# Transposing gathered expert rows by DMA from ScalarE's queue, one tile ahead, in place of TensorE and a VectorE copy

### What does this kernel compute?

```python
# N = 4096 tokens, D = 256, F = 1024, E = 8 experts, top 2 per token
x = x + _L0_gnn_ref(_layernorm(x), adj)
flat = _layernorm(x)
gates = softmax(flat @ router_w + router_b)
top_vals, top_idx = top_k(gates, 2)          # normalised, laid out as comb[t, e]
hidden = relu(einsum('td,edf->etf', flat, w1) + b1[:, None, :])
eout = einsum('etf,efd->etd', hidden, w2) + b2[:, None, :]
x = x + einsum('te,etd->td', comb, eout)
```

### What does the change do?

The transposes into PSUM, their PSUM tile, the float16 identity and VectorE's copy are gone. ScalarE issues, ahead of the hidden work of tile s, two DMA transposes (one for each 128 rows of tile s+1) from the gathered rows in SBUF into one of two SBUF buffers; TensorE waits for them by one semaphore for each buffer. GpSimd's gather waits for the transposes that read its buffer last, not for TensorE.

```diff
@@ -245,13 +244,12 @@
         x_g = sb("x_gathered", [P, 2, 2, XROW // 2], U32)
         g_idx = sb("g_idx", [P, 2, 2], U32)
         s_idx = sb("s_idx", [P, 2, 2], U32)
-        x_t = sb("x_t", [P, 2, DC, TT], F16)
+        x_t = sb("x_t", [P, 2, 2 * DC, TT], F16)
         tile_gate = sb("tile_gate", [P, 2, 2], F32)
         h_f = sb("h_f", [P, FC, TT], F32)
         h_hl = sb("h_hl", [P, 2, 2, FC, TT], F16)
         y1 = sb("y1", [P, 2, D], F32)
         y = sb("y", [P, 2, 2, D], F32)
-        xt_ps = ps("xt_ps", [P, 2, DC, TT], F16)
         h_ps = ps("h_ps", [P, FC, TT], F32)
         y_ps = ps("y_ps", [P, 2, 2, D], F32)
 
...
@@ -269,7 +267,7 @@
         w_resident = sem("w_resident_experts")
         idx_copied = sem("idx_copied")
         gathered = [sem("gathered0"), sem("gathered1")]
-        x_turned, x_t_ready, gate_copied = sem("x_turned"), sem("x_t_ready"), sem("gate_copied")
+        x_t_ready, gate_copied = [sem("x_t_ready0"), sem("x_t_ready1")], sem("gate_copied")
         product1, relu_ready, h_hi_ready, h_lo_ready = sem("product1"), sem("relu_ready"), sem("h_hi_ready"), sem("h_lo_ready")
         product2, y1_ready, y_ready = sem("product2"), sem("y1_ready"), sem("y_ready")
         s_idx_copied, scattered = sem("s_idx_copied"), sem("scattered")
...
@@ -481,24 +479,16 @@
         def tile_e(eng, s):
             return eng.value_load(tile_expert[0:1, bass.ds(s, 1)], min_val=0, max_val=E - 1)
 
+        def both_halves(s, u):
+            return (s // 2 + 1) * 32 if is_static(s) else (s - u) * 16 + 32
+
         def pe_experts(pe):
             pe.wait_ge(routed, 1)
-
-            def turn(s, u):
-
-                wait(pe, gathered[u], (s // 2 + 1) * 32 if is_static(s) else (s - u) * 16 + 32)
-                wait(pe, x_t_ready, s)
-                for hl in range(2):
-                    for c in range(DC):
-                        for half in range(2):
-                            m = nc.tensor.transpose(xt_ps[:, hl, c, half * P:(half + 1) * P],
-                                                    x_g[:, u, half, :].bitcast(F16)[:, hl * D + c * P:hl * D + (c + 1) * P], ident16[:])
-                m.then_inc(x_turned, 1)
 
             def first_product(s, u):
                 e = tile_e(pe, s)
                 pe.wait_ge(w_resident, e + 1)
-                pe.wait_ge(x_t_ready, s + 1)
+                pe.wait_ge(x_t_ready[u], both_halves(s, u))
                 for f in range(FC):
                     if f % 2 == 0:
                         wait(pe, relu_ready, (s - 1) * FC + f + 2)
...
@@ -508,7 +498,7 @@
                         for c in range(DC):
                             m = nc.tensor.matmul(o, w_res[:, bass.ds(e, 1), 0, wh, c * F + f * P:c * F + (f + 1) * P
                                                           ].rearrange("p o f -> p (o f)"),
-                                                 x_t[:, xh, c, :], start=(n == 0), stop=(n == 3 * DC - 1))
+                                                 x_t[:, u, xh * DC + c, :], start=(n == 0), stop=(n == 3 * DC - 1))
                             n += 1
                     if f % 2 == 1:
                         m.then_inc(product1, 1)
...
@@ -528,8 +518,6 @@
                 m.then_inc(product2, 1)
 
             def step(s, u, has):
-                with has(s):
-                    turn(s, u)
                 if not is_static(s) or s >= 2:
                     with has(s - 2):
                         second_product(s - 2, u)
...
@@ -543,6 +531,16 @@
 
         def act_experts(act):
             act.wait_ge(routed, 1)
+
+            def turn(s, u):
+
+                act.wait_ge(gathered[u], both_halves(s, u))
+                act.sem_inc(act_waited, 1)
+                for half in range(2):
+                    act.dma_start_transpose(x_t[:, u, :, half * P:(half + 1) * P],
+                                            x_g[:, u, half, :].bitcast(F16)[:, 0:2 * D]).then_inc(x_t_ready[u], 16)
+
+            turn(0, 0)
             act.wait_ge(scaled, 1)
 
             def hidden(s, u):
...
@@ -562,6 +560,9 @@
                         nc.scalar.activation(h_hl[:, u, 0, fs, :], h_f[:, fs, :], ACT.Copy).then_inc(h_hi_ready, 1)
 
             def step(s, u, has):
+                if not is_static(s) or s + 1 < EXPERT_TILES:
+                    with has(s + 1):
+                        turn(s + 1, 1 - u)
                 with has(s):
                     hidden(s, u)
 
...
@@ -587,15 +588,12 @@
 
             def take_rows(s, u, has):
 
-                with has(s):
-                    dve.wait_ge(x_turned, s + 1)
-                    flat4 = lambda a: a.rearrange("p h c t -> p (h c t)")
-                    nc.vector.tensor_copy(flat4(x_t[:]), flat4(xt_ps[:])).then_inc(x_t_ready, 1)
                 if not is_static(s) or s >= 2:
                     with has(s - 2):
                         combine(s - 2, u)
                 with has(s):
                     e = tile_e(dve, s)
+                    dve.wait_ge(gathered[u], both_halves(s, u))
                     wait(dve, y_ready, s - 1)
                     nc.vector.tensor_copy(tile_gate[:, u, :].rearrange("p (h o) -> p h o", o=1),
                                           x_g[:, u, :, :].bitcast(F32)[:, :, bass.ds(e + D, 1)]).then_inc(gate_copied, 1)
...
@@ -631,7 +629,7 @@
 
             def gather(s, u):
                 wait_apart(pool, gate_copied, s - 1)
-                wait_apart(pool, x_turned, s - 1)
+                wait_apart(pool, x_t_ready[u], both_halves(s, u) - 32)
                 nc.gpsimd.tensor_copy(g_idx[:, u, :], gather_idx[:, bass.ds(s, 1), :].rearrange("p o h -> p (o h)")
                                       ).then_inc(idx_copied, 1)
                 wait_apart(pool, idx_copied, s + 1)
...
```

More of the change, by code:

```diff
@@ L80, in gnn_moe_kernel @@
         ident = sb("ident", [P, P], F32)
-        ident16 = sb("ident16", [P, P], F16)
         w_norm = sb("w_norm", [P, 2, E], F32)
@@ L161, in gnn_moe_kernel @@
         constants_set = sem("constants_set")
-        pool_waited = sem("pool_waited")
+        pool_waited, act_waited = sem("pool_waited"), sem("act_waited")
         ln_moments, ln_sdev, ln_scale, ln_scale_r, ln_chain = (
@@ L764, in numbers @@
                                ).then_inc(constants_set, 1)
-            pool.wait_ge(ident_set, 2)
-            nc.gpsimd.tensor_copy(ident16[:], ident[:]).then_inc(constants_set, 1)
             numbers(lanes[:], [[1, P]], 0, 0)
@@ L776, in _ @@
             nc.gpsimd.memset(ones_row[:], 1.0).then_inc(constants_set, 1)
-            pool.wait_ge(constants_set, 10)
+            pool.wait_ge(constants_set, 9)
             nc.gpsimd.affine_select(out=earlier[:], in_=ones_b[:], compare_op=ALU.is_gt, fill=0.0, base=0,
@@ L1244, in _ @@
             nc.tensor.transpose(ep_ps[:, 0:E * FC], b1_rows[:], ident[0:E * FC, 0:E * FC]).then_inc(b1_turned, 1)
-            pe.wait_ge(constants_set, 11)
+            pe.wait_ge(constants_set, 10)
             pe.wait_ge(b1_squared, 3)
```

### What did one profiled run look like?

One profiled execution on the slowest core, in us unless ns is written; L12 is line 12 of the kernel. 1 busy time (PEld: TensorE's weight loads), 2 busy tenths in 40 slices (PEclk: granted clock), 3 DMA queues, 4 the chain that ended last, 5 costly groups with the idle time before them and its releaser, 6 DMA issues.

```text
span 1009.1 us, 23378 instructions
## 1 busy us (share of the span) xinstructions
PE 914.1 (91%) x7205; PEld 819.7 (81%) x7206; DVE 672.2 (67%) x1210; ACT 614.1 (61%) x1057; POOL 549.6 (54%) x465
## 2 busy tenths in 40 slices
PE   0599999999999999999995259999999999999994
PEld 0479898989998999998995148898998899899883
DVE  6878898888888889888888934344344444444431
ACT  5677677776777867777754125554564565565450
POOL 3445567565575655765534543555555555465553
PEclk9999999999999999999997559999999999999997
DMA  6654765556756557565336737333233233233222
GB/s 221 286 213 164 271 238 229 216 186 255 268 205 232 189 228 281 203 248 195 130 100 236 263 114 262 67 51 53 42 52 53 43 48 52 48 47 53 49 37 31
DMA packets 56522, 155.44 MB, mean 154 GB/s; under 512 B 9696, under 2 KB 43808, under 8 KB 48160
## 3 DMA queue, kind: packets, MB, share of 16 engines
q1 hardware_dynamic: 32944, 127.28, 34.1%
q0 software_dynamic: 13824, 19.18, 12.1%
q10 hardware_dynamic: 9712, 8.44, 2.5%
HBM read 119.88 MB, written 35.00 MB: 153 GB/s over the span
## 4 chain that ended last, share of the span: by engine, by line
PE 86%; DVE 6%; issue 3%; ACT 2%; DMA 2%; POOL 1%; SPq 0%; POOLq 0%; ACTq 0%; DVEq 0%
PE acc_ps L1268 22%; PE h_ps L509 19%; PE y_ps L524 18%; PE acc_ps L1273 12%; PE tr_ps L1253 11%; PE xt_ps L494 2%; PE lg_ps L1297 1%; DMA adj_tiles<-in_adj_dram 1%; DVE adj_tiles L1068 1%; DVE half_hot L406 1%; PE ep_ps L1288 1%; ACT mask L863 1%; POOL half_val L477 1%; PE ep_ps L1304 1%; ACT inc_hi L874 0%
## 5 line engine op out<-in xcount | busy, mean ns | idle before, releaser
L1268 PE MATMUL acc_ps<-cur,inc_hi 128*128 128x512 f32 x1024 | 371.9, 400 | 2.6 <-DVE inc_lo L1083 2.6
L1273 PE MATMUL acc_ps<-cur,inc_lo 128*128 128x256 f32 x1024 | 291.9, 290 | 6.2 <-DVE inc_lo L1083 6.2
L555 ACT ACTIVATE h_f<-h_ps,b_scaled,relu_scale 128x256 f32<-128x256 f32 x288 | 142.5, 560 | 185.8 <-PE h_ps L509 185.2
L1268 PEld LDWEIGHTS acc_ps<-cur,inc_hi 128*128 128x128 f32 x1024 | 194.6, 190 | 41.1 <-DVE inc_lo L1083 3.0
L1068 DVE SCALAR_TENSOR_TENSOR adj_tiles<-mask,rinv,adj_tiles 128x1024 f32<-128x1024 bf16 x128 | 204.6, 1599 | 0.0
L1273 PEld LDWEIGHTS acc_ps<-cur,inc_lo 128*128 128x128 f32 x1024 | 195.7, 191 | 8.0 <-DVE inc_lo L1083 6.7
L509 PE MATMUL h_ps<-x_t,w_resident 128*128 128x256 f16 x1728 | 196.8, 274 | 1.9 <-DVE x_t L593 1.0
L1083 DVE TENSOR_TENSOR inc_lo<-tr_ps,inc_hi 128x1024 fp32r<-128x1024 f32 x128 | 156.1, 1219 | 63.5 <-ACT inc_hi L874 63.4
L524 PE MATMUL y_ps<-w_resident,h_hl 128*128 x1728 | 194.4, 273 | 0.5 <-DVE h_hl L607 0.5
L607 DVE TENSOR_TENSOR h_hl<-h_f,h_hl 128x1024 f16<-128x1024 f32 x72 | 88.1, 1225 | 157.1 <-ACT h_hl L562 157.1
L650 POOL DMA_INDIRECT out_dram<-y,s_idx x72 | 115.6, 1605 | 136.6 <-DVE y L585 120.4
(11 more groups left out here) (137 smaller groups left out, 712.5 us busy)
## 6 DMA issues: line engine op xcount, KB each, us to landing
adj_tiles<-in_adj_dram SPq DMA_DIRECT2D x32, 2048.0 KB, 7.7
w_in<-in_L_ffn_w_dram SPq DMA_DIRECT2D x16, 1024.0 KB, 8.0
split_weights<-w_parts SPq DMA_DIRECT2D x16, 1024.0 KB, 5.9
w_resident<-split_weights SPq DMA_DIRECT2D x8, 2048.0 KB, 9.7
x_in<-in_x_dram SPq DMA_DIRECT2D x8, 512.0 KB, 5.4
x_res<-in_x_dram SPq DMA_DIRECT2D x32, 128.0 KB, 7.5
out_dram<-x ACTq DMA_DIRECT2D x32, 128.0 KB, 1.7
expert_inputs<-xhl ACTq DMA_DIRECT2D x32, 128.0 KB, 1.8
```

Of the source, the lines that this page charges most:

```text
L555: nc.scalar.activation(h_f[:, f, :], h_ps[:, f, :], ACT.Relu, bias=b1s[:, bass.ds(e, 1), f], scale=ch[:, bass.ds(e, 1)]).then_inc(relu_rea ...
L1268: return nc.tensor.matmul(acc, inc_hi[:, g % 2, j * P:(j + 1) * P], cur[:, jc, :, :].rearrange("p h d -> p (h d)"), start=(jc == 0), stop= ...
L1273: return nc.tensor.matmul(acc[:, 0:D], inc_lo[:, g % 2, j * P:(j + 1) * P], cur[:, jc, 0, :], start=False, stop=False)
```

### How long did it take before?

| | before |
|---|---|
| median of 3 executions | 1012.21 us (1010.78 to 1013.0) |
| the profiled execution's own time | 1010.86 us |
| its span in the profile | 1009.1 us |
| TensorE (PE) busy | 914.1 us, 91% |
| VectorE (DVE) busy | 672.2 us, 67% |
| ScalarE (ACT) busy | 614.1 us, 61% |
| GpSimd (POOL) busy | 549.6 us, 54% |
| first product, L509 | 196.8 us, x1728 |
| second product, L524 | 194.4 us, x1728 |
| gathers, L639 | x72 (two for each of 36 tiles) |

### What was expected?

The prediction took TensorE to bound the expert stage at 10.93 us a tile. From 1012.2 us it subtracted 16.2 us for the removed transposes and added 4 us at the start, giving 1000 us, range 994 to 1050.

### What happened to the run time?

New time over old: 1.0146, so slower.

The change makes the kernel slower: 1027.21 us (median of 4, 1026.53 to 1027.97) against 1012.12 us, a ratio of 1.0146 (95% interval 1.0134 to 1.0158), so +15.1 us. The forecast was 1000 us, within 994 to 1050, with chances of 0.51 for faster and 0.44 for slower. The time lies inside that range, but in the direction that was given the smaller chance.

A forecast was written before the change was run, and what follows sets the result against it.

The forecast's parts named there:

- What bounds the stage: Expert stage: TensorE sets 10.93 us a tile, 0.45 us of it row transposes; removing them over 36 tiles gains 16.2 us.
- Hidden work may slip, because its result is wanted only one tile later: ScalarE: gather wait and two transpose issues go into its 4.71 us idle stretch; hidden work may be delayed.
- The gather's landing time: Next tile's gather, issued by about 802.7 us, lands near 805.5 us, leaving about 8.7 us before the first product.
- The way to a slower kernel: Expert stage: transposes take 12 us from landing to ready, giving 12.1 us a tile, about 1055 us; chance of slower 0.44.
- The transposes' latency: Before the next first product: issuing and moving 256 KB by DMA takes a guessed 5 to 7 us, which fits.
- The start: First tiles: an unhidden DMA of about 5 us replaces 1.02 + 0.70 us, and queues are shared with weight loads: +4 us.

### Why was the prediction wrong?

**The main cause.** The DMA transposes were put on ScalarE ahead of each tile's hidden work, and that closed a loop over two tiles: gather, two issues (2.6 us), hidden work, VectorE's split, the older tile's combine behind it, scatter, next gather. The loop measured 22.57 us on average over fifteen turns (22.0 to 23.5 us) where TensorE needs 20.96 us for two tiles, and the tile period over 31 tiles rose from 10.93 to 11.29 us instead of falling to 10.48. That made the kernel slower (1027.2 us against 1012.1). Three changes to the kernels show it by experiment. With SyncE issuing the same transposes, and ScalarE still waiting for the gather, the kernel took 1005.2 us, with a period of 10.48 us. With ScalarE waiting and issuing as in the change but the gather one tile earlier, over four buffers, it took 1002.0 us, again with 10.48 us. With the old TensorE transposes kept and ScalarE's wait and issues merely added, it took 1053.5 us; there the delay also reached TensorE through VectorE's copy of the rows, so that figure is not the loop's alone.

**What bounds the stage: right.** The forecast was that TensorE sets 10.93 us a tile, that 0.45 us of it are transposes, and that 36 x 0.45 = 16.2 us can be won. The steady part of the old trace had TensorE without idle time, and all three kernels in which the loop was shortened or its gather came earlier (the two with SyncE issuing, the one with four buffers) run at 10.48 us a tile. The last of them took 1002.0 us, near the 1000 us that were forecast.

**The step that failed: "Hidden work may slip, because its result is wanted only one tile later".** The forecast put the gather wait and the two issues into ScalarE's longest idle stretch, 4.71 us, and let what did not fit slip at no cost. It looked at TensorE alone, and for TensorE it was nearly true. But the hidden work also has VectorE behind it. VectorE works in program order: the combine of the tile before follows the split of the newest hidden values. Before the change the split was done first, and the combine then waited 1.47 us for TensorE, so this order cost nothing. Once hidden work began up to 9.4 us after its product (product at 813.30 us, issue at 818.91, first activation at 822.68) instead of 1.7 us, the combine came late, and with it the scatter and the gather that ScalarE was about to wait for.

**The gather's landing time was taken as fixed.** The forecast had 8.7 us between the landing and the next first product, reading the landing from the old trace. After the change the landing depends on ScalarE itself. The reading was also about 1 us late: the 2.84 us of the gather's DMA count from the start of its issue and were added to its end (802.7 us), so the rows lay there near 804.1 to 804.6 us and not at 805.5. That too could have been a warning. From the first issue to the first activation the kernel after needs 3.8 us, so by estimate hidden work would start near 808 us instead of 805.3, even before a loop adds to it.

**The way to a slower kernel: right direction, other mechanism.** The forecast gave 0.44 to a slower kernel. It saw that a gather waits for a scatter and that a delay is shared by two periods, but it closed that loop with slow transposes of 12 us. They took 5.3 us, and what closed the loop were ScalarE's issues. That 1027.2 us lies inside the range of 994 to 1050 us is therefore luck. (In the program the gather stands behind the scatter four tiles back, not two as the forecast has it; two is the number of tiles that the loop spans. The 1055 us worked out for this case also lie outside the stated range.)

**The transposes' latency: right in the steady part.** The guess was 5 to 7 us from the gather's landing to ready rows. One chain of the kernel after has the gather landed at 796.47 us and the rows ready at 801.72 us, 5.3 us. The Trainium skill, page "VectorE: DVE Perf Modes", section "The three transpose paths", gives 1309 ns for a 128x128 bf16 transpose by DMA; no run here moved one block alone. Here eight such blocks for a tile took the 5.3 us with their issue, about half of eight times that figure, so it must not be multiplied by eight.

**What the wait alone and the issue alone do.** With SyncE issuing and ScalarE still waiting for the gather the time was 1005.2 us, the same as without the wait (1005.0 us). So the 2.6 us of issue time on ScalarE decide, as long as the gather comes late enough to be waited for; with the gather one tile earlier the same issues on ScalarE cost nothing in the steady part.

**The start: the size roughly right.** Four us were allowed and 3.4 us measured at tile 4: the first product came 4.5 us after the first transpose was issued, where TensorE and VectorE had needed 2.0 us, and tile 1's transposes ran beside a 2 MB weight load. What each part of it costs was not separated by a run. With SyncE issuing and no wait on ScalarE, one tile's transposes were issued behind SyncE's wait for a 2 MB load, in the queue of these loads, and its rows came 14.2 us after the start of the second issue. Tile 4 of that kernel began at 645.96 us where it had begun at 639.68 us before: 6.3 us later, 1.7 us of them from ahead of the stage and 4.6 us lost in the stage's start. Against the 13.8 us won over the 31 tiles that follow, that leaves the 7.5 us by which its span is shorter (1001.6 us against 1009.1).

### What carries over to other kernels?

Before an engine is given a wait and an issue ahead of its work, follow everything behind that work on every engine, in program order, back to the event it waits for. If the path closes, its length divided by the tiles that it spans has to stay under the bottleneck's period. Slack against the bottleneck engine says nothing about such a loop. Issue a DMA from an engine that has nothing else to do at that time (SyncE had weight loads to wait for in the first tiles, and one tile's rows came 14.2 us after their issue), or fetch its source so early that the wait is always over when the engine comes to it.

### What did the runs show of the hardware?

In the steady part a DMA transpose of 128 x 512 float16 values from SBUF to SBUF holds the issuing engine's program for 1.2 to 1.6 us (median 1.29 us; 1.21 and 1.37 us in the turn of 818.91 us), on SyncE much as on ScalarE (1.19 to 1.35 us, median 1.23), so a pair costs the engine mostly 2.5 to 2.6 us of program time though no instruction of it is counted busy. The Trainium skill, page "DMA: Bandwidth & Descriptors", section "Rules for kernel authors", says that spreading DMAs over issuing engines brings no bandwidth and only saves issue time. No run here compares the bandwidth. What the saved issue time is worth depends on where it stood: moving 2.6 us a tile from ScalarE to SyncE, with ScalarE's wait kept, took the time from 1027.2 to 1005.2 us.

The transposes land later beside bulk loads. From the start of the second issue it took 3.9 us in the steady part of the kernel after (2.5 us from the issue's end, the shortest and the longest alike from 700 to 980 us). In the first tiles, with the 2 MB weight loads in the other queue, it took up to 9.4 us from the issue's end. With SyncE issuing, into the queue of the loads, one pair took 14.2 us from the start of its second issue, and 8.8 us of these were that issue itself, which takes 1.2 us otherwise. In the kernel after, the transposes also raise the packets of their queue from 9,712 to 48,880 for 9.4 MB more, and yet it takes only 7.6% of the DMA engines' time instead of 2.5%.
